# Attention and routing loop of a fused block: routing two groups behind, the mask on ScalarE, a reordered setup and a finer weight split

**Profile.** The page is one execution under the profiler, slowest core; times in us unless marked ns, Lnnn a source line. Parts: engine busy times, 40 slices in busy tenths (PEclk is TensorE's granted clock), DMA queues, the critical chain, the costliest instruction groups (busy, mean ns, idle before and its releaser), DMA issues.

```text
span 543.5 us, 11400 instructions
## 1 busy us (share of the span) xinstructions
PE 426.2 (78%) x3127; PEld 373.4 (69%) x3127; DVE 433.0 (80%) x1357; ACT 381.6 (70%) x896; POOL 298.6 (55%) x293
## 2 busy tenths in 40 slices
PE   4798988888898885302999999999999999994000
PEld 1465766666576664201999999999999999993000
DVE  4668778888877776572799999999999999992495
ACT  3347665566656544610899999999999999994562
POOL 0000476666666657782155566556655555887275
PEclk9879899899989897555899999999999999998555
DMA  6943011111111111242122223222223222220899
GB/s 181 293 126 93 22 51 51 42 47 46 51 46 46 46 47 50 70 100 72 34 79 77 80 78 88 82 80 80 74 75 84 79 81 58 80 66 27 310 357 261
DMA packets 56168, 50.37 MB, mean 93 GB/s; under 512 B 8441, under 2 KB 45605, under 8 KB 56112
## 3 DMA queue, kind: packets, MB, share of 16 engines
q1 hardware_dynamic: 45616, 31.68, 21.2%
q0 software_dynamic: 8640, 17.06, 9.3%
q10 hardware_dynamic: 1856, 0.96, 0.8%
HBM read 27.22 MB, written 23.37 MB: 93 GB/s over the span
## 4 chain that ended last, share of the span: by engine, by line
PE 40%; ACT 19%; issue 14%; DVE 13%; POOL 7%; DMA 2%; POOLq 0%; DVEq 0%; ACTq 0%; SPq 0%
ACT stage L534 9%; PE bank L1113 6%; POOL routed L388 6%; PE kv L980 4%; PE bank L1004 4%; ACT rows L429 3%; PE bank L1117 3%; DVE bank L909 3%; ACT att L545 3%; PE kv L1100 2%; DVE Mst L651 2%; PE kv L1102 2%; PE bank L1015 2%; PE kv L1101 2%; PE bank L1100 2%
## 5 line engine op out<-in xcount | busy, mean ns | idle before, releaser
L397 POOL DMA_INDIRECT y_rows<-hn,rows x142 | 147.4, 1038 | 106.6 <-ACT hn L552 83.5
L388 POOL DMA_INDIRECT routed<-rows,pos x128 | 130.4, 1019 | 117.4 <-DVE pos L706 82.3
L878 DVE TENSOR_TENSOR gl<-stage,gh 128x1024 fp32r<-128x1024 f32 x71 | 86.6, 1220 | 4.4 <-ACT gh L539 4.3
L1113 PE MATMUL bank<-gh,W2s 128*128 128x256 f32 x568 | 80.0, 283 | 1.2 <-ACT hn L552 1.2
L539 ACT ACTIVATE gh<-stage 128x1024 fp32r<-128x1024 f32 x71 | 75.4, 1062 | 2.2
L534 ACT ACTIVATE stage<-kv,bs 128x256 f32<-128x256 f32 x144 | 56.7, 475 | 26.2 <-PE kv L1102 25.8
L1113 PEld LDWEIGHTS bank<-gh,W2s 128*128 128x128 f32 x568 | 73.4, 189 | 1.4 <-issue 1.4
L429 ACT ACTIVATE hn<-X,rs 128x128 f32<-128x128 f32 x64 | 26.4, 482 | 52.9 <-DVE rs L643 48.9
L871 DVE CAST W2s<-W2hl 128x1024 fp32r x71 | 49.3, 694 | 9.5 <-PE bank L1117 0.6
L534 ACT ACTIVATE stage<-bank,bs 128x256 f32<-128x256 f32 x140 | 55.1, 475 | 1.0 <-PE bank L1102 0.6
L888 DVE CAST W1s<-W1hl 128x1024 fp32r x71 | 48.6, 685 | 0.6 <-issue 0.6
(11 more groups left out here) (169 smaller groups left out, 1068.0 us busy)
## 6 DMA issues: line engine op xcount, KB each, us to landing
rows<-routed SPq DMA_DIRECT2D x71, 132.0 KB
X<-in_L_attn_x SPq DMA_DIRECT2D x64, 64.0 KB, 2.2
rows<-y_rows SPq DMA_DIRECT2D x8, 512.0 KB, 6.9
stage<-y_rows SPq DMA_DIRECT2D x8, 512.0 KB, 6.7
out<-X SPq DMA_DIRECT2D x12, 256.0 KB, 6.2
y_rows<-hn,rows POOLq DMA_INDIRECT x142
W1hl<-in_L_ffn_W SPq DMA_DIRECT2D x2, 1024.0 KB, 6.4
routed<-rows,pos POOLq DMA_INDIRECT x128, 2.3
```

Source lines behind the costliest of these rows:

```text
L388: pool.indirect_dma_start(routed, bass.IndirectOffsetOnAxis(pos[:, n % RB, k * BC + j:k * BC + j + 1], 0), rows[:, n % RB, k, j, :], None) ...
L397: pool.indirect_dma_start(y_rows, bass.IndirectOffsetOnAxis(tin[:, j.place, h, D:D + 1].bitcast(I32), 0), ysb[:, j.place % YSLOTS, h, :], ...
L878: dve.tensor_tensor(gl[:, b, :], g[:, b, :], gh[:, b, :].bitcast(F32), ALU.subtract).then_inc(S["gl_ready"], 1)
L1113: pe.matmul(y, W2s[:, b, f, i * D:(i + 1) * D], gh[:, b, f * TR:(f + 1) * TR], start=(f == 0 and i == 0), stop=False)
```

**Starting point.**

| | us |
|---|---|
| time, median of 3 runs | 544.89 (543.88 to 546.48) |
| the profiled execution's own time | 545.69 |
| its span | 543.5 |
| busy: PE, DVE, ACT, POOL | 426.2, 433.0, 381.6, 298.6 |

**Computes.**

```python
mod = (silu(c) @ wmod).reshape(32, 6, 1, 128)           # sa, ca, ga, sb, cb, gb
h = layernorm(x) * (1 + ca) + sa                        # x: 32 x 256 x 128, f32
q, k, v = h @ Wq.T, h @ Wk.T, h @ Wv.T                  # MEM = 32 columns each
for t in range(256):                                    # linear memory, one step a token
    r[t] = q[t] @ M.T
    M = 0.99 * M + v[t].T @ k[t] / 32                   # sum over the 32 batches
x = x + ga * (r @ Wo.T) * sigmoid(gate)
h = layernorm(x) * (1 + cb) + sb
logits = h @ Wg + bg                                    # 8 experts, the best 2 of each token
y = sum over those 2: weight * (gelu(h @ W1[e] + b1[e]) @ W2[e] + b2[e])   # 128 -> 512 -> 128
x = x + gb * y
```

**Change tried.**

- Routing takes group `w - 2` in window `w`, not `w - 3`; the second norm, its scale and its shift are all done for group `w - 1`. There is one window less.
- The mask leaves VectorE: ScalarE copies the scores from PSUM to `aS` in three blocks of columns with a scale for each row; the blocks that the mask zeroed are cleared once at the start. Scores are computed for 96 rows and 96 columns a chunk.
- On TensorE the order in a window is new: transposes first, updates ahead of ranks, three `keep_clock` matmuls in place of four.
- On VectorE the roots of the norm are finished ahead of the states, and the ranks are read between them. `rs` has two buffers.
- In the setup the first group's work is put ahead of later products, and the loads of biases and of group 2 go ahead of W1.
- The split of the weights is done in sixteen pieces on ScalarE and VectorE, not in four.

```diff
@@ sync: loads
             load_x(1)
-            load_w1(0)
             for dst, src in rest:
                 sp.dma_start(dst, src).then_inc(S["consts_in"], 16)
+            load_x(2)
+            load_w1(0)
             load_w1(1)
-            load_x(2)
...
-            sp.wait_ge(S["products"], 1)
+            sp.wait_ge(S["products"], 2)
@@ gpsimd
+            pool.memset(aS[:].rearrange("p c t -> p (c t)"), 0.0).then_inc(S["cleared"], 1)
@@ scalar
+            def masked(g):
+                act.wait_ge(S["s_ps"], g + 1)
+                at_least(act, S["o_ps"], g)
+                for t in range(1, TI):
+                    ins = act.activation(aS[0:t * NB, :, t * NB:(t + 1) * NB],
+                                         bank[4][0:t * NB, :].rearrange("p (c t) -> p c t", c=BC)[:, :, t * NB:(t + 1) * NB],
+                                         ACT.Copy, scale=mscale[0:t * NB, :])
+                ins.then_inc(S["a_ready"], 1)
...
-                part = W1hl[:, i * NE // 2:(i + 1) * NE // 2]
-                act.activation(part[:, :, 0], part[:, :, 1].bitcast(F32), ACT.Copy).then_inc(S["split_hi"], 1)
+                for e in range(i * NE // 2, (i + 1) * NE // 2):
+                    act.activation(W1hl[:, e, 0], W1hl[:, e, 1].bitcast(F32), ACT.Copy).then_inc(S["split_hi"], 1)
...
-            for w in range(-LEAD, NG + 3):
-                f, m, l = w + LEAD, w - 1, w - 3
+            norm_roots(0)
+            first_norm(0)
+            transposed(0)
+            norm_roots(1)
+            for w in range(NG + 2):
+                f, m, l = w + LEAD, w - 1, w - 2
+                if has(w) and w > 0:
+                    transposed(w)
                 if has(l):
                     transposed2(l)
                 if has(w):
                     queries_keys(w)
                 if has(l):
                     second_rows(l)
+                if normed(f):
+                    norm_roots(f)
                 if has(w):
                     values(w)
-                if w < 0 and has(w + 1):
-                    transposed(w + 1)
-                if normed(f):
-                    norm_roots(f)
+                    if w == 0:
+                        act.wait_ge(S["cleared"], 1)
+                    masked(w)
+                if has(m):
+                    second_norm(m)
                 if w == 0:
-                    act.wait_ge(S["consts_in"], 16 * len(rest))
+                    first_norm(1)
                 if has(f):
                     first_norm(f)
-                if w >= 0 and has(w + 1):
-                    transposed(w + 1)
-                if has(m):
-                    second_norm(m)
@@ vector
-            def masked(n):
-                dve.wait_ge(S["s_ps"], n + 1)
-                at_least(dve, S["o_ps"], n)
-                dve.tensor_tensor(aS[:], bank[4][:].rearrange("p (c t) -> p c t", c=BC),
-                                  square[:, P:2 * P].rearrange("p (a t) -> p a t", a=1).broadcast_to(
-                                      (P, BC, P)), ALU.mult).then_inc(S["a_ready"], 1)
...
-            for w in range(-1, NG + 3):
-                f, m, p, l = w + LEAD, w - 1, w - 2, w - 3
+            for w in range(NG + 2):
+                f, m, l = w + LEAD, w - 1, w - 2
...
                 if has(l):
-                    choice(l)
-                if has(w):
-                    masked(w)
+                    kl = best_two(l)
+                if normed(f):
+                    kr = root_inverse(f)
+                if has(l):
+                    kl = one_hot(l, kl)
+                if normed(f):
+                    kr = root_square(f, kr)
+                if has(l):
+                    taken(l, kl)
+                if normed(f):
+                    kr = root_error(f, kr)
                 if has(l):
                     counted(l)
                 if normed(f):
-                    kr = root_inverse(f)
+                    root_shift(f, root_refined(f, kr))
+                if has(w):
+                    state(w, 0)
+                    state(w, 1)
                 if has(l):
                     kl = ranked(l)
                 if has(w):
-                    state(w, 0)
...
+                    state(w, 2)
                 if has(l):
                     placed(l, kl)
                 if has(w):
-                    state(w, 1)
...
                     state(w, 3)
...
-                if has(p):
-                    dve.wait_ge(S["z2"], p + 1)
+                if has(m):
+                    z2 = rows[:, m % RB, 0, :, 0:D]
+                    dve.wait_ge(S["z2"], m + 1)
                     kz = scaled(z2, 4)
                     shifted(z2, 3, kz, "h2_ready")
@@ tensor
-                    cols = slice(j * P, (j + 1) * P)
-                    ins = pe.matmul(bank[4][:, cols], kT[:, b, cols], qT[:, b, cols], start=True, stop=True)
+                    earlier, later = slice(j * P, (j + 1) * P - NB), slice(j * P + NB, (j + 1) * P)
+                    ins = pe.matmul(bank[4][0:P - NB, later], kT[:, b, earlier], qT[:, b, later], start=True, stop=True)
...
-            for w in range(-1, NG + 3):
-                p, l = w - 2, w - 3
+            for w in range(NG + 2):
+                l = w - 2
+                if has(w):
+                    transposes(w)
+                if has(w) and w > 0:
+                    keep_clock(2)
+                if has(l):
+                    transposes2(l)
                 if has(w):
                     projections(w)
+                if w == 0:
+                    late_products()
                 values_logits(w, l)
+                if w == 0:
+                    biases()
                 if has(w):
                     scores(w)
+                    updates(w)
                 if has(l):
                     ranks(l)
                 if has(w):
-                    updates(w)
                     if w == 0:
                         pe.wait_ge(S["setup_done"], 1)
                     masked_values(w)
                     remembered(w)
-                    keep_clock(1)
-                if has(w + 1):
-                    transposes(w + 1)
-                if has(w):
-                    keep_clock(2)
-                if has(p):
-                    transposes2(p)
-                if has(w):
                     keep_clock(1)
```

More of the change, by code:

```diff
@@ L53, in shape_constants @@
     ti = p // NB
-    before = ti[:, None] < ti[None, :]
-    mask = np.where(before, DECAY ** (-1.0 - ti[:, None]) / NB, 0.0).astype(np.float32)
-    mask = np.broadcast_to(mask, (P, P))
+    mscale = (DECAY ** (-1.0 - ti) / NB).astype(np.float32)[:, None]
     kscale = (DECAY ** (TI - 1.0 - ti) / NB).astype(np.float32)[:, None]
@@ L62, in shape_constants @@
     small = np.concatenate([eye8, eye8 * REG, kscale,
-                            np.repeat(p[:, None], NE, axis=1), np.full((P, 1), EPS)], axis=1)
-    square = np.concatenate([ident, mask, tri, np.ones((P, P), np.float32)], axis=1)
+                            np.repeat(p[:, None], NE, axis=1), np.full((P, 1), EPS), mscale], axis=1)
+    square = np.concatenate([ident, tri, np.ones((P, P), np.float32)], axis=1)
     chunk = np.arange(NCH)
@@ L137, in build @@
         bT = sb("bT", [P, NE, FB + 1])
-        square = sb("square", [P, 4 * P])
+        square = sb("square", [P, 3 * P])
         ident = square[:, 0:P]
-        small = sb("small", [P, 3 * NE + 2])
+        small = sb("small", [P, 3 * NE + 3])
         expert_id, expert_base = small[:, 0:NE], small[:, NE:2 * NE]
         kscale, tile_id = small[:, 2 * NE:2 * NE + 1], small[:, 2 * NE + 1:3 * NE + 1]
-        eps = small[:, 3 * NE + 1:]
+        eps, mscale = small[:, 3 * NE + 1:3 * NE + 2], small[:, 3 * NE + 2:3 * NE + 3]
         dest = sb("dest", [P, 2, NCH], I32)
@@ L161, in build @@
         wsm = early[:, 4 * D:7 * D + MEM]
-        woT, b1S, b2S = kT[:, 0, 0:D], kT[:, 0, D:2 * D], kT[0:NE, 0, 2 * D:3 * D]
+        woT = kT[:, 0, 0:D]
         M0S = sb("M0S", [MEM, MEM])
@@ L174, in build @@
         mv = sb("mv", [P, 2 * BC, 2])
-        rs = sb("rs", [P, 4, 2 * BC])
+        rs = sb("rs", [P, 2, 4, 2 * BC])
         rows = sb("rows", [P, RB, 2, BC, ROWW])
         h2T = sb("h2T", [P, BC * P])
+        b1S, b2S = h2T[0:NE * FB, 0:D], h2T[0:NE, D:2 * D]
         chosen = sb("chosen", [P, BC, 8], U32)
@@ L217, in build @@
             "silu_ready", "transposed", "c_copied", "w_copied", "scales", "products", "mod_ready", "wv_ready",
-            "setup_done", "split_hi", "split_lo", "zeroed",
+            "cleared", "setup_done", "split_hi", "split_lo", "zeroed",
             "b_ps", "w1_copied", "w2_copied", "yT_ready", "yt_ps",
@@ L422, in norm_roots @@
                 act.wait_ge(S["ln_var"], n + 1)
-                act.activation(rs[:, 0, at], mv[:, at, 1], ACT.Sqrt, bias=eps).then_inc(S["ln_sd"], 1)
+                act.activation(rs[:, n % 2, 0, at], mv[:, at, 1], ACT.Sqrt, bias=eps).then_inc(S["ln_sd"], 1)
             def normalize(n, half, dst, done):
```

(97 more changed lines are left out.)

**Estimate beforehand.** VectorE's loop and GpSimd's scatters bound the first half. First scatter near 50 us, plus 161 us of scatters, 4 waits, 4 stretch, ends near 219 to 225; 24 to 30 us saved, some given back: 520 us, 8 in 10 between 511 and 532.

**Outcome.** Run time went down by 5.2%.

| | before | changed |
|---|---|---|
| time, median | 544.72 us | 516.88 us (514.8 to 517.67) |
| ratio of the times | | 0.9479 (0.9443 to 0.9515) |
| profiled execution, span | 545.69 us, 543.5 us | 514.8 us, 513.0 us |
| first expert tile on TensorE | 253.5 us | 222.6 us |
| from there to the end of the span | 290.0 us | 290.4 us |

The kernel is 5.2% faster. The expert and output stages last as long as before; all of the gain, 30.9 us in the two traces, lies ahead of them. (The medians differ by 27.8 us: the traced execution of the changed kernel is its fastest, and that of the kernel before is above its median.)

What follows compares the result with a forecast made beforehand.

Steps and rivals of the forecast that it cites:

- What bounds the kernel: Before the expert stage: it starts when GpSimd's row scatters end, so savings ahead arrive whole, 24 to 30 us.
- Earlier start: First scatter on GpSimd: near 50 us, with about 10 us gained from routing two groups behind.
- The setup: Ahead of the loop: the reordered setup may bring the first scatter 1 to 2 us earlier.
- The length of the scatter run: GpSimd: 128 scatters at 1.26 us are 161 us, plus about 4 us waits and about 4 us stretch.
- the stated 219 to 225: GpSimd: forecast end of the scatters, in us, against 248.9 in the kernel before.
- The window: Steady loop: period 10 to 10.8 us, near GpSimd's 10.1, from less VectorE mask work and updates not waiting behind routing.
- the mask's 0.68 us: VectorE in the steady loop, called nearly always busy: the change takes 0.68 us of mask off it.
- The rival: Loop: nearer routing exposes the norm-to-choice chain, period about 13 us, kernel 555 us; chance of any slower result 0.03.

**Why the prediction was right.**

The prediction was 520 us, 511 to 532; measured were 516.88 us. What bounds the kernel was right; several terms of the sum were not, and some of their errors cancel.

- **What bounds the kernel: right.** It said that the expert stage starts when GpSimd's 128 row scatters end, and that whatever is saved ahead of it arrives whole. This is the main cause of the measured gain: the scatters start 13.6 us earlier and, without waits between them, take 17.3 us less, so that the first expert tile came at 222.6 us instead of 253.5, and the rest lasted 290.4 us instead of 290.0. A memset ahead of each of the 128 scatters made each come 0.14 us later, 18 us in all. It moved the first expert tile of the changed kernel by 16.4 us (530.76 us in one run) and that of the kernel before, whose waits took most of it up, by 5.1 us (551.24 us in one run). The Trainium skill, "DMA: Bandwidth & Descriptors", section "SWDGE vs HWDGE vs iDMA", says that the descriptors of a DMA issued from GpSimd are worked out in software on its own cores. By that, each scatter costs GpSimd time of its own; the trace agrees, with 0.96 us of GpSimd and 0.30 us to the next for each.
- **Earlier start: right, and a little under.** It had the first scatter near 50 us, about 10 us of that from routing one window earlier; it was 47.6 against 61.2. The traces divide the 13.6 us. One window is 10.1 us (the first choice of the best two experts starts at 43.62 us, the next at 53.69). The choice at 53.69 us is itself 2.5 us ahead of the one in the same window of the kernel before (56.15). And the scatter follows its choice after 4.0 us, not 5.1. With the routing put back to three groups behind and all else kept, the first scatter came at 63.0 us, the first expert tile 12.0 us later than in the changed kernel and the time 10.4 us later. So the shorter lag is the larger part of the earlier start, but ahead of the 63.0 us TensorE also ran from 50 to 60 us at a granted clock of 0.65 of full speed, where the changed kernel had 1.00.
- **The setup: a term that stays open.** The prediction gave the reordered setup 1 to 2 us. The states of the first group started at 26.10 us instead of 26.50, 0.4 us earlier. VectorE reached the end of its setup later, at 21.7 us instead of 17.6, as the scales of later use were only moved behind the first group's work. The states of the second group started at 35.50 us instead of 38.26, with a granted clock of 1.00 instead of 0.80 from 30 to 40 us. How the 2.5 us by which that window runs ahead divide among the setup, the order in the loop and the clock, no run shows.
- **The length of the scatter run: right in sum, its terms not.** It added 161 us of scatters, 4 of waits and 4 of stretch, 169 us; it was 170.4. There were no waits, and the stretch was larger: busy time of 131.6 us for 128 scatters is 9 us over 128 times the median of 0.958. That the two errors nearly cancel is luck. From 50 us the terms make an end at 219 us; the upper end of the stated 219 to 225 has no term behind it. The last scatter ended at 217.9 us.
- **The window: right in size (10.07 us on the mean; it said 10 to 10.8), half wrong in cause.** It put the mask's 0.68 us on VectorE first, and only after it that updates no longer wait behind the routing. It called VectorE nearly always busy, but in the kernel before VectorE was busy for 97.7 of the 120 us from 60 to 180, and ScalarE waited 3.46 us in one window for the norm's shift. With the mask put back on VectorE alone the kernel took 516.11 us, a ratio of 0.9485 against 0.9479: nothing. With the old order of updates and ranks on TensorE and of roots, ranks and states on VectorE it took 531.69 us, 15.3 us more by the ratios, and the window went back to the 11.94 us of the kernel before. The order does it. The trace shows the way: updates that stand behind the ranks wait on TensorE for VectorE's choice, then VectorE waits for them (1.62 us), and the norm's shift comes after. ScalarE waits 3.53 us for that shift, not 0.31, and the second norm, the logits and the next choice hang on it. About 0.4 us of the window is a lower granted clock in every second window. That run put both engines' orders back at once, so the share of each is not shown. With the mask back on VectorE as well, that kernel took 530.89 us.
- **The rival: it did not come.** The prediction warned that routing one group nearer would tighten the chain from the second norm to the next choice and stretch the window to about 13 us, for 555 us in all. In the new order the nearer routing costs 0.2 us a window (10.07 us on the mean, against 9.86 with the routing three groups behind), and the window stays under the time of eight scatters. In the old order with the nearer routing the window was 11.94 us on the mean, as in the kernel before, which routed three groups behind. The kernel with the old order and the nearer routing took 531.69 us, still less than 544, as its first scatter came at 48.1 us and not at 61.2.

By the ratios, putting the lag back costs 10.4 us and putting the order back 15.3, together 25.7 of the 28.4 us measured. The remaining 2.7 us are about what the intervals leave open. No run took the setup, the split of the weights, ScalarE's new order or the filler matmul by itself.

**What to carry to other kernels.**

Where a later stage waits for a queue of many small issues, count what the issuing engine needs for all of them and look at two things: when the first can go, and how long the engine waits between them. Shortening the loop that feeds it pays until its period is down to the engine's own (here 10.6 to 10.7 us for eight scatters); from 10.7 to 10.0 us nothing more came. And before an operation is moved off a busy engine, look for a wait on another engine right behind it. In the old order the mask sat in such a wait, in the new one it only brought the window up to GpSimd's rate, and its removal was worth nothing in either, while the order of work on TensorE and VectorE was worth 15 us.

**What the runs showed of the hardware.**

**The granted clock fell in loops where TensorE waited for the choice.** TensorE was at full clock throughout the loop in the changed kernel (1.00 from 60 to 180 us). With the old order and a wait of 0.69 us before the ranks in each window, it was at 0.93 over the same stretch, falling to half, that is 1.2 GHz, in every second window, just behind such a wait; in the windows between it stayed at full behind the same wait. Eight updates took 1.91 us at the lower clock and 1.06 at the full one, and the windows 12.4 and 11.5 us. In the kernel before, with a wait of 0.45 us before the ranks, the clock was 0.96 over the stretch. That the waits are the cause was not isolated.

**A scatter on GpSimd can stretch beside VectorE's large two-input operations.** At the end of the kernel before, with splits of 2048 columns, and in the changed one, with pieces of 512:

```profile
232.80 4.49 DVE L849 TENSOR_TENSOR W1hl<-W1hl 128x2048 fp32r<-128x2048 f32 x2
...
233.60 2.31 POOL L388 DMA_INDIRECT routed<-rows,pos  x1 [0.30 <-issue]
...
236.22 1.90 POOL L388 DMA_INDIRECT routed<-rows,pos  x1 [0.30 <-issue]
```

```profile
200.85 4.90 DVE L868 TENSOR_TENSOR W1hl<-W1hl 128x512 fp32r<-128x512 f32 x8
...
203.27 1.50 POOL L387 DMA_INDIRECT routed<-rows,pos  x1 [0.30 <-issue]
...
205.66 5.07 DVE L875 TENSOR_TENSOR W2hl<-W2hl 128x512 fp32r<-128x512 f32 x8
...
206.88 0.96 POOL L387 DMA_INDIRECT routed<-rows,pos  x1 [0.30 <-issue]
```

Four scatters took 2.31, 1.90, 1.89 and 1.90 us beside the large pieces, 4.2 us over their usual length; three took 1.31, 1.50 and 1.50 us beside the small ones, 1.4 us over. In the loop the scatter that meets VectorE's product of hn with the scales took 1.35 us (107.51). The Trainium skill, "SBUF — State Buffer", section "Who interferes with whom", says that VectorE and GpSimd share a pair of ports under an exclusive lock, and that a VectorE operation with two SBUF inputs contends for it with a GpSimd operation that reads SBUF. The trace agrees in part: the stretch goes with the length of the piece. But beside the second half of the split in small pieces the scatters kept their 0.96 us, although beside the same half in large pieces they took 1.89 and 1.90; this stays unexplained here.
